# Macaron layer on eight cores: new instruction orders in the attention mixer, and waits for projections that count in issue order

## The diff under test

The four step lists, the two lists of row jobs with their pairs of banks, and the pairs of banks of the turns and late projections are new. The multiset of steps is unchanged. Waits on `projected` now count the position of the projection in TensorE's list (`PROJECTED_AT`) and no longer its index: before, project.4 was issued ahead of project.3; now the projections are issued in the order of their indices.

```diff
--- before.py
+++ after.py
@@ -392,53 +392,54 @@
             return [({"M": "max", "S": "scores"}[word[0]], tuple(map(int, word[1:4])), int(word[5])) for word in text.split()]
 
         PE_STEPS = steps("""
-            project.0 project.1 project.2 project.4 project.3 rows.xxx v.2 project.5 rows.xxx v.1 rows.bbyaa v.3
-            rows.yyy project.6 rows.y max_turn.0 rows.yy max_turn.1 rows.aaaaxxxaaaxxbbyyybbbba value.00 rows.axyyy
-            value.01 rows.byyaxbb value.02 rows.yyybbbb sum.00 max_turn.2 rows.axxbaaaa value.03 rows.byyyaaa sum.02
-            rows.yyyy value.10 rows.byyyabbbbbbaxxbb value.11 max_turn.3 value.12 rows.xxxxbbb sum.10 rows.xxxa value.13
-            rows.axxx sum.12 rows.axxyya value.20 value.21 rows.xxxbaaaaaxxxb max_turn.4 value.22 rows.xxxx value.23
-            sum.20 sum.22 rows.xxxxaaaa value.30 rows.byyya value.31 rows.bbbb value.32 value.33 sum.30 sum.33
+            project.0 project.1 project.2 project.3 v.3 v.1 rows.ababab v.2 rows.aabaababa project.4 rows.babababbb
+            project.5 max_turn.0 project.6 max_turn.1 rows.abaababababbaabbabbaabbababbababbaaaababbaabaabba value.00
+            rows.aababababa value.01 rows.ababab value.02 max_turn.2 sum.00 rows.bababababb value.03 rows.babbabab
+            sum.02 rows.bbababbabab value.10 rows.aabaabababa value.11 rows.abababaaaa value.12 max_turn.3 rows.aabab
+            sum.10 rows.bababbab value.13 rows.abababab sum.12 rows.aababaabaaa value.20 rows.aababbabbbbbbbbbababa
+            value.21 value.22 max_turn.4 value.23 rows.aaabaabababa sum.20 sum.22 rows.abbababa value.30
+            rows.bbababbabbab value.31 value.32 sum.33 value.33 sum.30
             """)
 
         ACT_STEPS = steps("""
-            load_exp.0 split.0 split.1 split.2 take_q.4 split.3 take_q.5 split.4 v_take.0 split.5 take_q.6 max_turn.0
-            max_turn.1 scores.000 scores.020 scores.010 scores.001 split.6 scores.011 scores.021 scores.030 split_w.0
-            scores.031 max_turn.2 scores.100 split_w.1 scores.101 take_o.0 split_w.2 scores.120 scores.111 scores.121
-            scores.110 split_w.3 split_w.4 scores.131 max_turn.3 round_o.0 scores.130 scores.201 scores.200 scores.210
-            take_o.1 scores.211 round_o.1 scores.221 scores.220 scores.230 max_turn.4 scores.231 scores.310 split_w.5
-            scores.301 take_o.2 scores.300 scores.330 scores.311 round_o.2 scores.321 scores.320 scores.331 take_o.3
+            load_exp.0 split.0 split.1 split.2 split.3 v_take.0 take_q.4 split.4 take_q.5 max_turn.0 take_q.6 max_turn.1
+            scores.000 scores.010 scores.031 scores.001 split.5 scores.011 scores.020 scores.030 split.6 scores.021
+            max_turn.2 scores.100 split_w.0 scores.131 take_o.0 scores.101 scores.111 scores.110 round_o.0 scores.121
+            scores.120 scores.130 split_w.1 max_turn.3 split_w.2 scores.201 scores.200 scores.211 take_o.1 scores.230
+            scores.220 split_w.3 scores.210 scores.221 round_o.1 scores.231 split_w.4 max_turn.4 take_o.2 split_w.5
+            scores.330 scores.301 scores.300 scores.310 scores.311 scores.321 scores.320 scores.331 round_o.2 take_o.3
             round_o.3
             """)
 
         DVE_STEPS = steps("""
-            rotate.0 rotate.1 rotate.2 split.1 split.2 rotate.4 rotate.3 max.011 max.010 rotate.5 max.000 max.001
-            max.021 max.020 max.031 max.030 max_split.0 max_split.1 rotate.6 max.120 max.101 max.111 max.130 max.121
-            max.110 max.100 max.201 max.131 max_split.2 max.230 max.211 max.210 max.221 max.200 max.220 normalise.0
-            max.301 max.231 max_split.3 max.300 max.321 max.331 max.311 normalise.1 max.320 max.330 max.310 max_split.4
-            add_exp.210 add_exp.211 add_exp.230 add_exp.231 normalise.2 add_exp.310 add_exp.311 add_exp.321 add_exp.320
+            rotate.0 rotate.1 rotate.2 split.1 split.2 rotate.3 max.000 max.001 max.010 max.030 max.021 rotate.4 max.020
+            max.011 max_split.0 max.031 max_split.1 rotate.5 rotate.6 max.111 max.101 max.100 max.110 max.120 max.131
+            max.121 max.230 max.130 max_split.2 max.211 max.210 max.201 max.200 normalise.0 max.231 max.220 max.221
+            max_split.3 max.320 max.310 max.321 max.300 normalise.1 max.311 max.331 max.301 max.330 max_split.4
+            add_exp.211 add_exp.210 add_exp.230 add_exp.231 normalise.2 add_exp.310 add_exp.311 add_exp.320 add_exp.321
             normalise.3 scale_o.3 split_o.3
             """)
 
         POOL_STEPS = steps("""
-            rotate.0 split.0 rotate.3 rotate.4 split.3 rotate.5 split.4 split.5 rotate.6 split.6 add_exp.010 add_exp.011
-            add_exp.030 split_w.0 add_exp.031 split_w.1 split_w.2 add_exp.111 add_exp.110 scale_o.0 add_exp.131
-            add_exp.130 split_o.0 split_w.3 scale_o.1 split_w.4 split_o.1 split_w.5 scale_o.2 split_o.2
+            rotate.0 split.0 rotate.3 split.3 rotate.4 split.4 rotate.5 rotate.6 split.5 add_exp.011 add_exp.010
+            add_exp.031 add_exp.030 split_w.0 split.6 scale_o.0 add_exp.110 add_exp.111 add_exp.131 add_exp.130
+            split_o.0 split_w.1 split_w.2 scale_o.1 split_w.3 split_o.1 split_w.4 scale_o.2 split_o.2 split_w.5
             """)
 
         ROW_JOBS = (
             row_jobs("""
-                M010:1 M000:0 M020:0 M030:2 M120:1 S000:2 S020:3 S010:0 M130:3 M110:2 M100:1 S030:0 M230:0 M210:1 S100:0
-                M200:0 M220:2 S120:0 S110:0 M300:0 S130:0 S200:1 S210:2 M330:1 M320:0 M310:2 S220:1 S230:0 S310:0 S300:2
-                S330:1 S320:1
+                M000:0 M010:0 M030:3 M020:0 S000:1 S010:3 M100:2 M110:0 M120:2 S020:3 S030:1 M230:0 M130:2 M210:1 S100:0
+                M200:2 S110:2 M220:1 S120:2 S130:1 M320:2 M310:0 S200:0 M300:1 S230:0 S220:2 S210:0 M330:2 S300:0 S330:1
+                S310:1 S320:1
                 """),
             row_jobs("""
-                M011:0 M001:1 M021:2 M031:1 M101:0 M111:1 S001:2 S011:1 M121:0 S021:0 M201:2 M131:1 M211:2 S031:1 M221:2
-                S101:1 S111:1 S121:2 M301:1 M231:2 S131:1 M321:1 S201:2 M331:0 M311:0 S211:2 S221:0 S231:2 S301:1 S311:0
-                S321:2 S331:0
+                M001:2 M021:1 M031:3 M011:1 M111:2 M101:0 S031:1 S001:3 S011:1 M131:0 M121:2 S021:1 M211:0 M201:2 S131:1
+                S101:0 S111:1 M231:0 S121:0 M221:0 M321:2 S201:1 S211:2 M311:1 M331:1 S221:2 M301:0 S231:1 S301:2 S311:2
+                S321:0 S331:2
                 """),
         )
 
-        PAIRS = {("max_turn", 0): 2, ("max_turn", 1): 3, ("max_turn", 2): 0, ("max_turn", 3): 2, ("max_turn", 4): 1, ("project", 4): 0, ("project", 5): 2, ("project", 6): 3}
+        PAIRS = {("max_turn", 0): 1, ("max_turn", 1): 3, ("max_turn", 2): 2, ("max_turn", 3): 1, ("max_turn", 4): 2, ("project", 4): 2, ("project", 5): 2, ("project", 6): 0}
         ADDED_TO = {(0, 1): 0, (0, 3): 2, (1, 1): 0, (1, 3): 2, (2, 1): 0, (2, 3): 2, (3, 1): 0, (3, 2): 0}
 
         PASSES_OF = {"max": 3, "scores": 4}
@@ -474,6 +475,7 @@
             ADDED_BY.update((job, (done, n + 1)) for n, job in enumerate(job for step, job in steps_of if step == "add_exp"))
         FIRST_OF = {(kind, unit[0]): unit for kind, unit in reversed(PE_STEPS) if kind in ("value", "sum")}
         LAST_OF = {(kind, unit[0]): unit for kind, unit in PE_STEPS if kind in ("value", "sum")}
+        PROJECTED_AT = {index: n for n, index in enumerate(index for step, index in PE_STEPS if step == "project")}
         EXP_AT = {job: n for n, job in enumerate(job for step, job in ACT_STEPS if step == "scores")}
 
         def wait_released(eng, use):
@@ -679,7 +681,7 @@
                     act.wait_ge(projected_v, TILES)
                     act.activation(mag[:, 1, :], banks[:, V_BANK, :], ACT.Copy).then_inc(v_taken, 1)
                 if step == "take_q":
-                    act.wait_ge(projected, index + 1)
+                    act.wait_ge(projected, PROJECTED_AT[index] + 1)
                     act.activation(rotation(index)[0], pair_of("project", index)[:, 0, :],
                                    ACT.Copy).then_inc(projection_taken, 1)
                 if step == "split":
@@ -852,7 +854,7 @@
                         bank = PROJECTIONS[index][3]
                         if index == 0:
                             dve.wait_ge(tables_loaded, 32)
-                        dve.wait_ge(projected, index + 1)
+                        dve.wait_ge(projected, PROJECTED_AT[index] + 1)
                         dve.tensor_tensor(rotated, banks[:, bank, at], cos[:, at], ALU.mult).then_inc(rotate_read, 1)
                         dve.stream_shuffle(other, banks[:, bank, at], SWAP_PAIRS).then_inc(rotate_read, 1)
                     else:
```

## What the kernel has to compute

```python
x = x + 0.5 * ffn(layernorm(x))      # 2:4 sparsified silu(gate) * up, inner width 2048
x = x + attention(layernorm(x))      # 16 heads of 32, 4 key/value heads, rotary positions
x = x + 0.5 * ffn(layernorm(x))

# attention
Qr, Kr = rope(x @ W_q), rope(tile(x @ W_k))
scores = einsum(Qr, Kr) / 32 ** 0.5
out = softmax(scores) @ tile(x @ W_v) @ W_o
```

## The kernel as it stood

| what | before |
|---|---|
| median of 3 runs | 395.69 us (395.52 to 396.54) |
| profiled execution, its own time | 394.26 us |
| span of its slowest core (all cores 391.3 to 392.2) | 392.2 us |
| TensorE (PE) busy, matmul | 379.5 us, 97% |
| TensorE weight loads (PEld) busy | 292.5 us, 75% |
| VectorE (DVE) busy | 232.1 us, 59% |
| ScalarE (ACT) busy | 168.5 us, 43% |
| GpSimd (POOL) busy | 200.3 us, 51% |
| PE's share of the chain that ended last | 75% |

### Profiler output for the unedited kernel

The page is one execution under the profiler, slowest core; times in us unless marked ns, Lnnn a source line. Parts: engine busy times, 40 slices in busy tenths (PEclk is TensorE's granted clock), DMA queues, the critical chain, the costliest instruction groups (busy, mean ns, idle before and its releaser), DMA issues.

```text
span 392.2 us, 5522 instructions; the slowest of 8 cores (391.3 to 392.2 us)
## 1 busy us (share of the span) xinstructions
PE 379.5 (97%) x2144; PEld 292.5 (75%) x2144; DVE 232.1 (59%) x343; ACT 168.5 (43%) x227; POOL 200.3 (51%) x150
## 2 busy tenths in 40 slices
PE   7899999999999999999999999899999999999996
PEld 5788788888888868776554444698878888888874
DVE  4711864943822996787875966622492863743493
ACT  1744183164055226227486683326445137124120
POOL 3558059177047254395999741318509647213032
PEclk9999999999999999999999999999999999999999
DMA  8956106236124100000040310003703605000002
GB/s 213 279 158 197 72 12 210 102 108 177 40 64 152 52 0 2 0 0 3 2 137 26 104 61 0 0 2 112 208 3 122 201 10 174 31 1 2 0 0 107
DMA packets 9385, 30.82 MB, mean 79 GB/s; under 512 B 1040, under 2 KB 1424, under 8 KB 9360
## 3 DMA queue, kind: packets, MB, share of 16 engines
q1 hardware_dynamic: 9360, 30.48, 24.5%
HBM read 29.43 MB, written 1.05 MB: 78 GB/s over the span
## 4 chain that ended last, share of the span: by engine, by line
PE 75%; DVE 14%; ACT 5%; DMA 2%; issue 2%; POOL 1%; SPq 1%; DVEq 0%; POOLq 0%
PE banks L952 38%; PE banks L960 14%; PE banks L1020 9%; PE banks L1106 5%; PE banks L1070 4%; DMA stage<-weights 2%; PE banks L1027 2%; DVE first L759 2%; DVE top L760 1%; PE banks L1053 1%; DVE mag L762 1%; DVE keep L781 1%; DVE h L788 1%; DVE h L801 1%; PE banks L928 1%
## 5 line engine op out<-in xcount | busy, mean ns | idle before, releaser
L544 POOL TENSOR_TENSOR w<-stage,w 128x1024 fp32r<-128x1024 f32 x26 | 65.1, 2524 | 42.5 <-ACT w L613 42.4
L952 PE MATMUL banks<-xt_hi,w 128*128 128x512 f32 (+1 forms) x304 | 83.5, 358 | 1.7 <-DVE xt_lo L743 0.9
L952 PE MATMUL banks<-xt_hi,wb 128*128 128x512 f32 x256 | 80.0, 390 | 0.9 <-DVE h L801 0.9
L801 DVE TENSOR_TENSOR h<-h,banks 128x512 f32<-128x512 f32 x32 | 22.0, 686 | 96.8 <-ACT h L646 96.8
L646 ACT ACTIVATE h<-banks 128x512 f32<-128x512 f32 x32 | 19.1, 597 | 118.2 <-PE banks L952 118.2
L952 PEld LDWEIGHTS banks<-xt_hi,w 128*128 128x128 f32 x304 | 54.4, 189 | 11.2 <-DVE xt_lo L743 1.6
L952 PEld LDWEIGHTS banks<-xt_hi,wb 128*128 128x128 f32 x256 | 48.0, 188 | 11.7 <-DVE h L801 1.7
L952 PE MATMUL banks<-xt_lo,w 128*128 128x512 f32 (+1 forms) x152 | 54.0, 356 | 0.0
L544 POOL TENSOR_TENSOR odd<-stage,odd 128x1024 fp32r<-128x1024 f32 x8 | 21.4, 2693 | 59.0 <-ACT odd L613 59.0
L952 PE MATMUL banks<-xt_lo,wb 128*128 128x512 f32 x128 | 49.8, 389 | 0.0
L960 PE MATMUL banks<-odd 128*128 128x512 f32 x192 | 45.3, 392 | 1.3 <-POOL odd L571 1.3
(11 more groups left out here) (121 smaller groups left out, 541.3 us busy)
## 6 DMA issues: line engine op xcount, KB each, us to landing
stage<-weights SPq DMA_DIRECT2D x53, 512.0 KB, 4.2
residual<-tokens SPq DMA_DIRECT2D x4, 256.0 KB, 4.4
out<-residual SPq DMA_DIRECT2D x3, 256.0 KB, 2.1
cos<-cosines SPq DMA_DIRECT2D x1, 256.0 KB, 10.0
sin<-sines SPq DMA_DIRECT2D x1, 256.0 KB, 10.6
out<-residual SPq DMA_DIRECT2D x2, 128.0 KB, 1.8
ident<-identity SPq DMA_DIRECT2D x1, 64.0 KB, 5.5
```

The lines of the kernel that those rows point to most:

```text
L544: pool.tensor_tensor(piece_home(n, 1), stage[:, n % SLOTS, :], piece_home(n, 0).bitcast(FP32), ALU.subtract).then_inc(w_lo_by_pool, 1)
L801: dve.tensor_tensor(h[u % 2][:, r, :], h[u % 2][:, r, :], gu[:, r % 2, 1, :], ALU.mult).then_inc(h_done, 1)
L952: last = nc.tensor.matmul(gu[:, r % 2, kind, at], w[a][:, k, r, :], xt[b][:, k, at], start=k == 0 and n == 0, stop=k == KC - 1 and n == 2)
```

## Forecast, written ahead of the run

The prediction took TensorE to bound the kernel in the mixer: 395.7 - 1.3 (pace) - 1.0 (end) = 393.4 us, then 0.3 us off the gain for new waits, giving 393.7 us, range 391.9 to 396.2 us.

## On the chip

About level: a run takes 0.45% more time than it did.

| what | before | after |
|---|---|---|
| median | 395.42 us (8 runs) | 397.23 us (8 runs, 395.54 to 398.74) |
| ratio to the kernel before | 1 | 1.0045 (95% interval 1.0027 to 1.0062) |
| profiled execution, its own time | 394.26 us | 395.54 us |
| spans of its cores | 391.3 to 392.2 us | 390.6 to 393.6 us |
| mixer (first matmul of v.0 to first of the output projection), by core | 89.9 to 90.2 us | 89.3 to 89.4 us on five cores, 90.9 to 91.2 us on three |

The account below looks back on a forecast made before the run.

Parts of the forecast that it names:

- the order's pace, 1.3 us: Mixer's row products on TensorE: 15 fewer same-pair neighbours at 0.085 us each save 1.3 us.
- one sum step less behind the last addition, 1.0 us: End of the mixer: sum.33 goes ahead of value.33, leaving one sum step behind VectorE's last addition, 1.0 us less.
- 0.3 us for new waits: Allowance for new waits, taken off the summed gain: 0.3 us, moving the forecast from 393.4 to 393.7 us.
- The strongest way to a slower time: Before value.00 and at later turns: three more full bank drains, 3.6 us, giving 397.0 us; slower by over 0.3%: 0.12.

Follow-up runs that it names:

- its two variants: The kernel before with VectorE held up by extra operations, 402.48 us, ratio 1.0161; the kernel before with sum.33 moved ahead of value.33, 395.39 us, ratio 0.9969.

## Review

### Why the prediction was wrong

**The main cause of the outcome.** The new order puts a 128x1024 operation of GpSimd beside the four additions of VectorE that TensorE waits for in the mixer's chunk 2. The additions take 6.8 us and TensorE waits, 0.76 and 1.30 us with 1 us of matmuls between. This costs in two ways.

Every core pays for the longer additions. With one wait added that lets GpSimd begin only when the additions are done, and every list as in the change, the additions took 4.6 us, the mixer of cores at full clock 87.5 to 87.9 us instead of 89.3 to 89.4, some 1.8 us less, and the kernel 393.87 us against 396.30 for the kernel before on the same chip, ratio 0.9945 (0.9915 to 0.9974).

Some cores pay for the clock as well. In the second wait or right behind it TensorE's granted clock falls to half for about 3.4 us. Two of eight cores in each of two profiles of the changed kernel had that fall, and such a core's mixer is some 1.5 us longer (90.8 to 91.0 us against 89.3 to 89.4). The time is that of the slowest of eight cores. In nine executions of the changed kernel 32 of 72 cores had a mean clock of 0.997 or less, and 6 of them 0.992 or less; in 28 of the kernel before, on the same chip, it was 31 of 224 and 3. The mean span of all cores was the same, 392.6 us, while the median slowest core stood at 394.5 against 393.5 us. In the eight executions of the first measurement 27 of 64 cores of the changed kernel were at 0.997 or less, 12 of them at 0.992 or less.

With the longer wait filled with extra matmuls and nothing else changed, the mixer of a core at full clock stayed at 89.3 to 89.4 us, but only 16 of 96 cores were at 0.997 or less, and none at 0.992 or less. The kernel took 395.45 us, where the changed kernel took 396.51 us on the same chip and the kernel before 395.51. The ratio was 0.9990 (0.9971 to 1.0009), apart from the changed kernel's 1.0045 (1.0027 to 1.0062) of the first measurement; the changed kernel's ratio in the second, 1.0014 (0.9983 to 1.0046), is too wide to be told from either. As far as these ratios tell, the clock makes the step from level to slower, and the long additions had eaten most of the gain before it.

**Why TensorE waited.** Two things met. Counted from the mixer's first matmul, on core 7 of both profiles, the new order brought TensorE to the sums of chunk 2 at 76.1 us where it was 77.0. And VectorE's four additions, which the sums wait for, began at 72.3 us instead of 72.0 and ended at 79.1 instead of 77.3: they took 6.8 us instead of 5.3. All that was lost against the 4.6 us lies in one of them, which took 3.42 us where the three others took 1.21, beside GpSimd's 128x1024 subtraction, which itself took 3.2 us instead of 2.4. In the kernel before, the first addition took 1.94 us beside a smaller GpSimd operation.

The Trainium skill, page "SBUF — State Buffer", section "Who interferes with whom", states that a VectorE instruction with two SBUF inputs contends with a GpSimd instruction that reads SBUF. The traces agree: the additions lost 2.2 us beside one GpSimd operation that alone takes 2.4 us.

**The step "the order's pace, 1.3 us".** The prediction held that two row products in a row that read the same head pair cost 0.085 us more than two that alternate, and that the new order has 53 such neighbours where the old one has 68. The direction was right. The traces give a sum for it: from the start of each run of row products to TensorE's next step, all of them took 41.8 to 42.1 us on the cores before and 41.0 to 41.1 us on the cores at full clock after, 0.9 us less and not 1.3. With the overlap removed they took 40.6 to 40.9 us. In each case 0.5 to 1.0 us of waits lie inside, so the price of one neighbour is not isolated.

**The step "one sum step less behind the last addition, 1.0 us".** Right in kind, 0.8 us in size, measured by moving that step alone in the kernel before. TensorE had other work left there and became the bound itself.

**The step "0.3 us for new waits".** This one failed, and with it the sum. The prediction looked for new waits only at the banks of the row products, and took the additions of chunk 2 as they were. No row stood behind the 0.3 us. In its place the runs show 1.8 us on every core, for the additions that GpSimd holds up, and 1.5 us more on each core whose clock falls. The prediction priced a wait at its own length, without the clock that can go with it, and it reasoned on one core, where the metric is the slowest of eight. On cores at full clock a part of the gain was there: their mean span was 391.8 us against 392.3 us on the same chip, 0.5 us less (391.5 us in the first measurement), while the forecast was 2.0.

**The strongest way to a slower time.** The prediction saw it in three more full drains of banks in the stretch of 49 row products ahead of the first value step. That stretch took 8.9 us, from 175.8 to 184.7 us on core 7, and its waits for ScalarE and VectorE that the trace shows were 0.18, 0.18 and 0.16 us. The loss came from another place, over 40 us later.

**The fall at the turns.** A second place where the clock falls, at about 152 us, is in code that the change leaves alone. It was seen on one core of eight in four of the five profiles with the new order (not in the second one of the changed kernel as it stands), and not in that of the kernel before or of its two variants. Whether the new order makes it more frequent stays open: with the overlap removed 17 of 88 cores were lowered, against 25 of 168 before. What the cores at 0.986 and 0.990 went through, in executions of the changed kernel of which there is no trace, is also open; the kernel before with VectorE held up shows half clock for some 10 us in one piece on three cores.

### What to carry to other kernels

Where the traces show falls of TensorE's clock, a wait of one or two microseconds is priced at its own length plus that of a fall times its chance, and on eight cores the chance is that at least one core falls (here a fall cost 1.5 us, and two of eight cores had it in each of two profiles). After a new order of work, look at two-operand SBUF work of VectorE that lies beside GpSimd's, as neither list shows what the pair costs; one added wait on the engine that has time may decide whether the new order gains at all (ratio 0.9945 with it; 1.0045 and 1.0014 without). When one engine is made faster, check which producer it now overtakes.

### What the runs showed of the hardware

- TensorE's granted clock has two levels here, 1 and 0.5 of full speed (2.4 and 1.2 GHz), and it fell behind a stretch that was not empty: on core 2 of the changed kernel TensorE was busy 1.06 us of the 2 us from 228 us on, and the clock fell at 230.4 us, in a wait of 1.30 us, for 3.4 us. The same stretch brought a fall on two cores of eight and none on the others; what decides between the cores is not shown. With matmuls put in that wait (busy 1.56 us of the 2 us from 228 us on, on core 2) no core of the profile fell there. The Trainium skill, page "TensorE: Matmul & The Clock Gate", section "What's actually happening", states that the default is the throttled state and that activity releases it. The traces agree: the clock stood at half in or behind the wait and was back at 1 while TensorE worked.
- Behind a wait of 3.9 to 4.1 us with nothing in it, all eight cores fell, and the half clock lasted 3.4 us on two cores, 6.8 us on three and 10.2 us on three.
- A 128x1024 float32 addition of VectorE takes 1.15 us with GpSimd idle (four in 4.62 us). Beside one 128x1024 GpSimd subtraction four took 6.82 us, of which 3.42 us fell to one. A 128x512 subtraction of VectorE took 0.69 us alone and 2.10 us beside GpSimd.
